# A mixture-of-experts kernel: the indirect gathers of 24 batches moved into the expert stage

### Which function is being tuned?

```python
x = x + tanh(g_xattn[0]) * L0_xattn(layernorm(x), ctx_1024, ...)   # 8 heads of 64, 77 keys
x = x + tanh(g_ffn[0])   * L0_ffn(layernorm(x), ...)               # 16 experts, top 2
x = x + tanh(g_xattn[1]) * L1_xattn(layernorm(x), ctx_1024, ...)   # 16 heads of 8, 77 keys
x = x + tanh(g_ffn[1])   * L1_ffn(layernorm(x), ...)               # fp8-rounded 128x128 product

def L0_ffn(x, Wg, bg, bias, W1, b1, W2, b2):
    logits = einsum('sbd,de->sbe', x, Wg) + bg + bias
    vals, idx = top_k(logits, 2)
    w = softmax(vals)
    cw = einsum('sbk,sbke->sbe', w, one_hot(idx, 16))
    h = relu(einsum('sbd,edh->esbh', x, W1) + b1)
    y = einsum('esbh,ehd->esbd', h, W2) + b2
    return einsum('esbd,sbe->sbd', y, cw)
```

### Which lines change?

The gathers write into rows of `moe_in`, which nothing reads once the scatters are done, instead of four small buffers. 24 batches (48 gathers) are gathered in the expert stage, one gather for each 1.5 tiles from the second chunk's eighth tile on. In stage C two gathers are issued a step up to step 17, one a step after that until all are issued; within a step they stand behind the addition of the product's bias and wait for the step's transposed scores. On VectorE the normalised rows of the second attention are made behind the two maxima instead of ahead of them.

```diff
@@ -120,6 +120,8 @@
     LEADC = LAST_LAG_C + 1
     TURN = 8
     PICK_LAG = 11
+    EARLY = CB - CB // 4
+    ONE_A_STEP = 18
     ROUTE0 = CB + LAST_LAG_A
     ROUTE0 += -ROUTE0 % TURN
 
@@ -244,8 +246,7 @@
 
         PT1 = [cc(NG * TAIL) for _ in range(2)]
         KB1 = [cc(GH * KW) for _ in range(2)]
-        assert cc.at >= cb.at
-        gy = [[cc(D) for _ in range(2)] for _ in range(2)]
+        cc.at = max(cc.at, cb.at)
         ctxc = [cc(KW + KEYS) for _ in range(4)]
         one_hot = cc(GH * KW)
         sum1 = cc(NKB * KEYS)
@@ -314,6 +315,11 @@
 
             engine.nop(nofuse=True)
 
+        def gathered(b, k):
+
+            at = k * CB + b % CB
+            return XN[:, at:at + 1, :].rearrange("q o d -> q (o d)")
+
         def row(ap, parts=P):
 
             return ap.rearrange("(o n) -> o n", o=1).to_broadcast([parts, ap.shape[0]])
@@ -588,12 +594,27 @@
                               wv1[:, :].rearrange("q (g e) -> q g e", g=NG)[:, :, q * DH1:(q + 1) * DH1]).then_inc(s["c_consts"], 1)
             pool.wait_ge(s["c_consts"], 4 + 5 * GH)
 
-            def gather(b, p, c):
-                wait_free(pool, s["x2_made"], b - 1)
+            def gather(b, k):
+
+                p = b % 2
+                if k == 0:
+                    wait_free(pool, s[f"gy_made{p}"], (b - p) * 16)
+                    wait_free(pool, s["x2_made"], b - CB + 1)
                 apart(pool)
-                for k in range(2):
-                    g.indirect_dma_start(out=gy[k][p], out_offset=None, in_=ys_flat[c][:, :],
-                                         in_offset=bass.IndirectOffsetOnAxis(ap=POS[k][:, b:b + 1], axis=0)).then_inc(s[f"gy_made{p}"], 16)
+                g.indirect_dma_start(out=gathered(b, k), out_offset=None, in_=ys_flat[b // CB][:, :],
+                                     in_offset=bass.IndirectOffsetOnAxis(ap=POS[k][:, b:b + 1], axis=0)).then_inc(s[f"gy_made{p}"], 16)
+
+            for p in range(2):
+                pool.wait_ge(s[f"ys_stored{p}"], NG_B // 2 * 16)
+            for i in range(2 * EARLY):
+
+                pool.wait_ge(s["xsT_mm"], NT + 8 + 3 * i // 2)
+                gather(i // 2, i % 2)
+
+            def gathers_of(t):
+
+                n = 2 * EARLY + (2 * t if t < ONE_A_STEP else ONE_A_STEP + t)
+                return [(i // 2, i % 2) for i in range(n, n + (2 if t < ONE_A_STEP else 1)) if i < 2 * NB]
 
             def step_c(t):
                 if (b := t.at(12)) is not None:
@@ -606,13 +627,16 @@
                     pool.wait_ge(s["xn3_made"], b + 1)
                     g.tensor_tensor(XR[:, bass.ds(b, 1), :].rearrange("q o d -> q (o d)"),
                                     XR[:, bass.ds(b, 1), :].rearrange("q o d -> q (o d)"), bo1[:, :], ALU.add).then_inc(s["x2b_made"], 1)
-                if (b := t.at(0)) is not None:
-                    gather(b, t.par(0), t.chunk)
                 if (b := t.at(15)) is not None:
                     p = t.par(15)
                     pool.wait_ge(s["y4_made"], b + 1)
                     wait_free(pool, s["obs_made"], b - 1)
                     g.tensor_tensor(y4b[p], y4[p], fbias[:, :], ALU.add).then_inc(s["y4b_made"], 1)
+                if gathers_of(t.value):
+
+                    wait_free(pool, s["ST_mm"], t.seen(6, 1))
+                for b, k in gathers_of(t.value):
+                    gather(b, k)
                 if (b := t.at(12)) is not None:
                     p = t.par(12)
 
@@ -637,13 +661,11 @@
                     g.tensor_tensor(rsc[t.par(0)][:, cols], vc[t.par(0)][:, cols], mhalf[:, cols], ALU.pow).then_inc(s["rsc_made"], 1)
 
             for first, last, peeled in c_spans():
-                if first in (0, CB):
-
-                    for p in range(2):
-                        pool.wait_ge(s[f"ys_stored{p}"], (NCH if first else 1) * NG_B // 2 * 16)
 
                 def step(t):
-                    t.chunk = 0 if first < CB else 1
+                    if t.value == CB - EARLY:
+                        for p in range(2):
+                            pool.wait_ge(s[f"ys_stored{p}"], NCH * NG_B // 2 * 16)
                     step_c(t)
                 run_steps(pool, NB, first, last, peeled, step, TURN, LEADC)
 
@@ -1070,20 +1092,20 @@
                     p = t.par(1)
                     dve.wait_ge(s[f"gy_made{p}"], (b - p) * 16 + 32)
                     wait_free(dve, s["x2_made"], b)
-                    V.scalar_tensor_tensor(uc, gy[0][p], WT[0][:, bass.ds(b, 1)], res(b), ALU.mult, ALU.add).then_inc(s["u_made"], 1)
+                    V.scalar_tensor_tensor(uc, gathered(b, 0), WT[0][:, bass.ds(b, 1)], res(b), ALU.mult, ALU.add).then_inc(s["u_made"], 1)
                 if (b := t.at(11)) is not None:
                     p = t.par(11)
                     dve.wait_ge(s["z4_made"], b + 1)
                     wait_free(dve, s["q4_made"], b - 1)
                     V.tensor_scalar(c4[p].bitcast(I32), z4[t.ring(11, 4)].bitcast(I32), EXP_BITS, None,
                                     ALU.bitwise_and).then_inc(s["m4_made"], 1)
+                largest(0)
+                largest(1)
                 if (b := t.at(2)) is not None:
                     dve.wait_ge(s["rsc_made"], b + 1)
                     wait_free(dve, s["xT3_mm"], b - 1)
                     V.tensor_scalar(xn3[t.par(2)], res(b), mvc[t.par(1)][:, 0:1], rsc[t.par(1)][:, 0:1], ALU.subtract,
                                     ALU.mult).then_inc(s["xn3_made"], 1)
-                largest(0)
-                largest(1)
                 if (b := t.at(9)) is not None:
                     wait_edge(dve, t, s["rsc_made"], b + 8)
                     wait_free(dve, s["z4_made"], b - 1)
@@ -1092,7 +1114,7 @@
                 if (b := t.at(1)) is not None:
                     p = t.par(1)
                     dve.wait_ge(s["u_made"], b + 1)
-                    V.scalar_tensor_tensor(res(b), gy[1][p], WT[1][:, bass.ds(b, 1)], uc, ALU.mult, ALU.add).then_inc(s["x2_made"], 1)
+                    V.scalar_tensor_tensor(res(b), gathered(b, 1), WT[1][:, bass.ds(b, 1)], uc, ALU.mult, ALU.add).then_inc(s["x2_made"], 1)
                 wait_free(dve, s["KT_mm"], t.seen(4, 1))
                 if (b := t.at(8)) is not None:
                     wait_edge(dve, t, s["Y1_mm"], b + 1)
```

### What did one profiled run look like?

One profiled execution on the slowest core, in us unless ns is written; L12 is line 12 of the kernel. 1 busy time (PEld: TensorE's weight loads), 2 busy tenths in 40 slices (PEclk: granted clock), 3 DMA queues, 4 the chain that ended last, 5 costly groups with the idle time before them and its releaser, 6 DMA issues. The chain is left out here.

```text
span 1173.7 us, 40437 instructions
## 1 busy us (share of the span) xinstructions
PE 1038.0 (88%) x13498; PEld 847.5 (72%) x13498; DVE 821.1 (70%) x2572; ACT 586.3 (50%) x1415; POOL 648.8 (55%) x1155
## 2 busy tenths in 40 slices
PE   4999999987999995699859996899999999998893
PEld 4788887865777774488758984677777777776672
DVE  1777777776777775655525555778888888887784
ACT  2666666653566662244425552345545545454464
POOL 2333333323777677567640005477777777777756
PEclk9999999997999997699979996999999999999997
DMA  3422113221443300244333331111111111111101
GB/s 74 88 49 46 38 45 75 72 68 45 106 105 89 90 19 29 84 137 145 107 92 112 109 91 48 32 30 37 44 40 43 44 40 43 43 41 41 39 24 31
DMA packets 106902, 74.39 MB, mean 63 GB/s; under 512 B 21360, under 2 KB 98288, under 8 KB 106736
## 3 DMA queue, kind: packets, MB, share of 16 engines
q1 hardware_dynamic: 98544, 55.40, 18.0%
q0 software_dynamic: 8192, 16.79, 4.7%
HBM read 38.60 MB, written 33.55 MB: 61 GB/s over the span
## 5 line engine op out<-in xcount | busy, mean ns | idle before, releaser
L656 ACT ACTIVATE arena<-PS 77x512 f32<-77x512 f32 (+4 forms) x736 | 304.9, 441 | 454.9 <-PE PS L1172 265.5
L1172 PE MATMUL PS<-arena 128*32 128x128 f32 (+5 forms) x9488 | 452.6, 291 | 49.9 <-issue 16.7
L1172 PEld LDWEIGHTS PS<-arena 128*32 128x32 f32 (+4 forms) x9488 | 352.0, 145 | 129.7 <-issue 37.1
L1172 PE MATMUL PS<-w,arena 128*128 x960 | 191.7, 318 | 1.2 <-ACT arena L656 0.4
L518 POOL DMA_INDIRECT moe_rows<-arena x128 | 127.4, 996 | 71.8 <-POOL arena L514 49.5
L533 POOL TENSOR_TENSOR arena<-arena,minus_half 128x2 f32<-128x2 f32 (+1 forms) x70 | 47.5, 679 | 188.3 <-DVE arena L830 166.6
L595 POOL DMA_INDIRECT arena<-moe_results,slot x128 | 128.7, 1005 | 40.7 <-issue 31.6
L1172 PEld LDWEIGHTS PS<-w,arena 128*128 128x128 f32 x960 | 135.5, 195 | 17.0 <-issue 4.5
L637 POOL TENSOR_TENSOR arena<-arena,minus_half 128x2 f32<-128x2 f32 (+1 forms) x71 | 51.1, 720 | 172.7 <-DVE arena L1151 168.9
L1053 DVE TENSOR_TENSOR arena<-PS,b_rows 128x256 f32<-128x256 f32 x160 | 67.8, 424 | 79.0 <-PE PS L1172 65.5
L1172 PEld LDWEIGHTS PS<-arena,wk_wq 128*128 128x128 f32 x512 | 80.6, 198 | 45.6 <-issue 43.0
(11 more groups left out here) (149 smaller groups left out, 1656.5 us busy)
## 6 DMA issues: line engine op xcount, KB each, us to landing
moe_rows<-zeros SPq DMA_DIRECT2D x64, 160.0 KB, 2.5
arena<-moe_rows SPq DMA_DIRECT2D x40, 256.0 KB
moe_results<-arena SPq DMA_DIRECT2D x40, 256.0 KB
residual<-in_x SPq DMA_DIRECT2D x64, 64.0 KB
w<-in_W SPq DMA_DIRECT2D x32, 128.0 KB
arena<-in_ctxC SPq DMA_DIRECT2D x64, 64.0 KB
out<-arena SPq DMA_DIRECT2D x64, 64.0 KB, 1.6
arena<-in_ctxT SPq DMA_DIRECT2D x32, 77.0 KB
```

What stands on the lines that cost most here:

```text
L656: A.activation(o, i, ACT.Copy).then_inc(s[done], 1)
L1172: return T.matmul(o, l, r, start=start, stop=stop)
```

### How fast was the old version?

| | before |
|---|---|
| median of 3 runs | 1174.06 us (1169.97 to 1175.59) |
| profiled execution, its own time | 1175.44 us |
| its span | 1173.7 us |
| busy: PE, DVE, ACT, POOL | 88%, 70%, 50%, 55% |
| expert stage, second chunk | about 611 to 705 us of the span |
| stage C | about 705 to 1173.7 us |
| 900 to 1000 us: PE, DVE, ACT, POOL busy | 92.68, 85.02, 51.46, 78.17 us |
| gathers (L595), 128 of them | 128.7 us busy, first at 611.2 us, last at 1112.5 us |

### What was expected?

The prediction took TensorE to set the last stage's pace. Its terms, -4 + 1.5 + 1 = -1.5 us, plus perhaps a microsecond or so saved by a quicker restart, gave 1171 us from about 1174, range 1163 to 1178.

### What happened to the run time?

Faster: a run takes 1.7% less time than it did.

The changed kernel took 1154.2 us (median of 4 runs, 1153.06 to 1154.98) against 1173.48 us before (median of 4 runs, 1169.97 to 1175.59); the ratio is 0.983, with a 95% interval from 0.982 to 0.985. It is faster by 1.7%, outside the forecast range.

The account below looks back on a forecast made before the run.

Parts of the forecast that it names:

- gathers are hidden there, so moving them saves nothing in a full step: Last stage, full steps: TensorE sets the pace and GpSimd's gathers are hidden, so moving them saves 0.
- The start of the last stage: Last stage's start: gathers no longer need the buffer of two batches before; 4 of 5.5 us of waits saved.
- The fuller clock: Restart at the last stage: a quicker restart at fuller clock may save a further microsecond or so.
- The gathers beside the experts: Second half of the experts: 48 gathers slow TensorE by a third of 4.5 us, adding 1.5 us.
- Late pairs: Last stage, steps 13 to 17: pairs of gathers delay quantised rows, 0.7 us a step; 1 us likely, 2 at most.
- The order on VectorE: Last stage: moved VectorE instruction waits 0.22 us for GpSimd, but VectorE later waits 0.63 us for TensorE; counted as nothing.

Follow-up runs that it names:

- The additions: Kernel before with each gather of batches 2 to 63 replaced by a GpSimd addition of 128x576 numbers, which VectorE waits for; 1175.0 us (one run) against 1179.53 us.

### Why was the prediction wrong?

The kernel got 1.7% faster, 1173.5 to 1154.2 us, where 1171 us (1163 to 1178) was forecast.

**The main cause.** While GpSimd issues a gather in the last stage, results of TensorE reach their readers late, and two gathers in a step cost far more than one. Before, every full step had two gathers and took 6.69 us; now 48 of the 128 gathers run beside the experts, and from step 18 on a step has one and takes 5.98 us. With only this part of the change made (old place in GpSimd's step, old order on VectorE) the kernel already took 1149.3 us, 0.974 of before (0.969 to 0.978). With powers of the same GpSimd time in place of the gathers, the kernel before fell from 1181.9 to 1130.2 us (one run each) and its step to 6.02 us. With no gathers in the last stage a step took 5.79 us. So of the 0.90 us that two gathers add to a step, some 0.23 goes with GpSimd's time in its order and 0.67 with the gathers themselves.

**The step that failed: "gathers are hidden there, so moving them saves nothing in a full step".** That put 0 where the 53 steps behind the ten with two gathers gave 32.2 us. It rested on TensorE being 92.7% busy from 900 to 1000 us, and on ScalarE being released by the scores only 3.12 us after they began, which was read as TensorE's pace. It was a delay: without a gather beside it the same release comes after 2.20 us. TensorE's row hides it, since the ends of its matmuls are modelled and its next product starts at the same offset in both. The trace of before held the evidence: after the last gather, from 1117.03 us on, a step lasts 5.77 us, the release comes after 2.20 us and VectorE's reciprocal starts 4.37 us after the scores, where it is 5.28 us with two gathers. That comparison of steps with and without gathers was not made. The late release is the sign of the cost more than its size: with one gather a step at the old place the release still came 2.96 us after the scores, but the reciprocal started after 4.38 us and the step took 6.06 us. Most of the cost is the second gather's, which runs beside TensorE's later products and holds back the reciprocal.

**The start of the last stage, forecast -4 us.** The chain at the stage's start, where a gather waits for the buffer of two batches before, was to go: VectorE's four waits for gathers, 5.5 us, did vanish, but the way from the end of the experts to the first reciprocal went from 29.7 to 31.0 us. VectorE now waits there for GpSimd's reciprocal root, which still stands behind a pair of gathers (1.26 and 1.54 us in two of these steps). One wait had covered the other. The new place adds to it, because there a gather also waits for the transposed scores, ahead of the root: with the gathers put back to their old place this way took 28.3 us in two traces. So the removed chain was worth about 1 us and not 4, and the new place took 2.6 us back. With no gathers in the last stage it took 23.7 us. The fuller clock that was counted on at the restart did not come either: in the 40 us behind the experts' last addition the granted clock was 0.70 on average, against 0.74 before.

**The gathers beside the experts, forecast +1.5 us.** The mechanism was right, the term mis-sized: the stage's end moved by 4.4 us. The gathers disturb as the scatters do (214 to 216 matmuls in 30 us against 226), without their copies on GpSimd; charging them a third of the scatters' cost had no row behind it. The size varies: the second chunk, from its first addition to its last, took 97.8 to 102.5 us in five traces with these gathers and 95.2 to 95.9 us in four without.

**Late pairs, forecast +1 us in steps 13 to 17.** A pair of gathers behind the scores was to delay the quantised rows. The ten steps from 8 to 17 took 73.8 us instead of 69.0. The quantised rows are not the way: steps 8 to 12 have none and take 7.37 us as well. A pair behind the scores falls on the products with values and sums, and the reciprocal is released 6.00 us after the scores instead of 5.28. With the old place put back the ten steps took 70.2 us.

**The order on VectorE, forecast 0.** VectorE's normalised rows, moved behind the two maxima, were counted for nothing. Near enough: with the old order put back a step with one gather took 6.04 instead of 5.98 us. Made alone on the kernel before, the move gave nothing: three of four runs took 1204 to 1207 us and one 1182.3, against 1179.05 without it. In the trace of one of the three a step takes 7.38 us and both gathers run ahead of the scores' reader; why the fourth run differs isn't shown.

The sum from the traces is +4.40 + 1.26 + 4.75 - 32.22 = -21.81 us of span, against -4 + 1.5 + 1 + 0 = -1.5 us forecast. The steps behind the ten with two gathers, forecast at 0, are more than the whole miss; the other three terms each came out higher than forecast and hid 12 us of it.

### What carries over to other kernels?

Compare steps that have the suspect work with steps that have none, at a pipeline's edges for instance, before calling it hidden; an engine that looks busy, with modelled ends, may be delivering late, and the reader's release time shows it. Gathers in a step of dense small matmuls cost more than their engine's idle time says, and they cost less beside large ones: 48 of them cost 4.4 us beside the experts in the trace after, 0.09 us each, while in the last stage two a step cost 0.67 us over the same GpSimd time. To see by what an instruction costs, put another of the same length in its place, and look for what the stand-in itself slows.

### What did the runs show of the hardware?

A gather that runs beside the 32-row products of the transposed scores holds up the release of their reader by about its own length: 0.92 us for the one that overlaps them in the kernel before (3.12 against 2.20 us) and 2.0 us where two do (4.23 us with VectorE's order alone changed, 4.2 us in the last eight steps with gathers of the kernel before). Powers and additions on GpSimd of the same length hold up nothing (2.21 us). By which path a gather does it, whether through its issue, its descriptors or its transfers, no run here shows.

The Trainium skill, page "SBUF — State Buffer", section "SBUF: two separate sides", says that on the engines' side only the port pair shared by VectorE and GpSimd causes contention, and that TensorE and ScalarE never wait for anyone there. It calls the pair an exclusive lock for a whole instruction, between a GpSimd instruction and a VectorE instruction that is in a two-port mode or reads two inputs from SBUF. The additions agree with a lock: VectorE's conversion beside them took 1.27 us instead of 0.34 and ended as they ended. The powers do not: the same conversion began at 911.27 us, in the middle of powers that ran from 910.22 to 912.63 us, and took 0.33 us. Contention at that pair alone can't be the whole story of a gather here, whose cost appears at TensorE's readers; the measurement decides, but it doesn't say that a port is the path.

GpSimd's record of a gather isn't its landing: at the start of the last stage before, VectorE was released by a gather at 710.42 us whose record ended at 708.90. The Trainium skill, page "Perfetto Trace Analysis", section "DMA Instruction — SWDGE (GPSIMD)", says that such a record ends when the last descriptor is written; the trace agrees, with these 1.5 us.
